# Reordered logits, routing, weight split and last-stage entry in a two-layer mixture-of-experts kernel, with one bias moved to TensorE

**Profiler page.** How to read it: one execution, slowest core, us unless ns; L and a number is a source line. 1 busy time by engine, 2 the same in 40 slices (tenths; PEclk the granted TensorE clock), 3 DMA queues, 4 the chain that set the end, 5 groups by cost and what they waited for, 6 DMA issues and landing times.

```text
span 803.5 us, 19370 instructions
## 1 busy us (share of the span) xinstructions
PE 724.2 (90%) x6270; PEld 536.8 (67%) x6270; DVE 547.2 (68%) x1096; ACT 405.3 (50%) x853; POOL 339.5 (42%) x346
## 2 busy tenths in 40 slices
PE   3989889989999899886999999999999978888898
PEld 1446677777775565565777667777777767666786
DVE  2696677676664675754776955587666678888854
ACT  2852266656654566233455223533433466666674
POOL 0000255545541771045663222245556367777500
PEclk9999999999999999988999999999999999999999
DMA  6920046656651445026553223456655334444311
GB/s 216 326 94 1 26 139 205 183 165 211 183 123 61 136 142 210 1 73 219 157 158 105 68 62 82 120 160 161 170 156 131 95 93 127 133 125 121 91 49 47
DMA packets 74651, 102.92 MB, mean 128 GB/s; under 512 B 12128, under 2 KB 60576, under 8 KB 73920
## 3 DMA queue, kind: packets, MB, share of 16 engines
q1 hardware_dynamic: 59968, 64.46, 25.3%
q0 software_dynamic: 13296, 36.32, 17.1%
q10 hardware_dynamic: 1296, 0.91, 0.3%
HBM read 69.47 MB, written 27.98 MB: 121 GB/s over the span
## 4 chain that ended last, share of the span: by engine, by line
PE 62%; DVE 13%; ACT 12%; issue 10%; DMA 2%; POOL 1%; DVEq 0%; SPq 0%; ACTq 0%; POOLq 0%
PE bank L669 6%; PE bank L671 5%; PE bank L670 5%; PE bank L685 5%; PE bank L703 5%; PE bank L705 5%; PE bank L704 5%; ACT W1f L1089 4%; PE bank L580 2%; PE bank L581 2%; DVE work L1570 2%; PE bank L582 2%; PE bank L648 2%; PE bank L594 2%; ACT W1f L1082 2%
## 5 line engine op out<-in xcount | busy, mean ns | idle before, releaser
L435 POOL DMA_INDIRECT xg<-in_x,gather_cond x71 | 80.7, 1137 | 156.1 <-DVE gather_cond L1295 87.7
L435 POOL DMA_INDIRECT xg<-cond_out,gather_ffn x78 | 75.6, 969 | 166.6 <-PE bank L648 111.8
L970 ACT ACTIVATE hb_hi<-bank 128x512 f16<-128x512 f32 (+1 forms) x149 | 73.4, 493 | 81.0 <-PE bank L685 81.0
L1388 DVE TENSOR_TENSOR hs<-bank,xT_sb 128x512 f32<-128x512 f32 x78 | 53.8, 690 | 50.9 <-PE bank L671 45.5
L703 PE MATMUL bank<-W2f,hb_hi 128*128 x312 | 85.6, 274 | 0.2 <-DVE hb_lo L1397 0.2
L704 PE MATMUL bank<-W2f,hb_lo 128*128 x312 | 85.6, 274 | 0.0
L705 PE MATMUL bank<-W2f,hb_hi 128*128 x312 | 85.6, 274 | 0.0
L685 PE MATMUL bank<-cf,hs 128*128 128x128 f32 x454 | 75.0, 276 | 8.4 <-DVE hb_lo L1397 8.1
L446 POOL DMA_INDIRECT We<-cond_experts_out,slot_cond x64 | 63.5, 992 | 39.9 <-DMA cond_experts_out<-yo 19.5
L830 PE MATMUL bank<-hidden 128*128 128x256 f16 x256 | 58.9, 277 | 19.9 <-DVE hidden L1588 19.9
L685 PEld LDWEIGHTS bank<-cf,hs 128*128 128x128 f32 x454 | 57.1, 143 | 25.9 <-DVE hs L1388 8.1
(11 more groups left out here) (235 smaller groups left out, 1977.3 us busy)
## 6 DMA issues: line engine op xcount, KB each, us to landing
ffn_experts_out<-yo SPq DMA_DIRECT2D x78, 128.0 KB
cond_experts_out<-yo SPq DMA_DIRECT2D x71, 128.0 KB
spare<-in_wexp SPq DMA_DIRECT2D x16, 512.0 KB, 4.0
W1f<-in_xT SPq DMA_DIRECT2D x8, 512.0 KB, 6.7
W1f<-in_wexp SPq DMA_DIRECT2D x8, 512.0 KB, 6.5
cond_out<-We SPq DMA_DIRECT2D x32, 128.0 KB, 2.4
We<-norms SPq DMA_DIRECT2D x8, 512.0 KB
spare<-in_x SPq DMA_DIRECT2D x32, 128.0 KB, 2.6
```

What stands on the lines that cost most here:

```text
L435: pool.indirect_dma_start(out=to, out_offset=None, in_=src, in_offset=bass.IndirectOffsetOnAxis(ap=idx[:, t:t + 1], axis=0),).then_inc(x_i ...
L970: nc.scalar.activation(f2(hb_hi[:, T % 2, 0:n // P]), o[:, 0:n], how).then_inc(hhi_done, 1)
```

**Timings so far.**

| | us |
|---|---|
| median of 3 runs (lowest, highest) | 804.97 (801.77, 805.11) |
| the profiled execution, its span | 805.48, 803.5 |
| busy: TensorE / VectorE / ScalarE / GpSimd | 724.2 / 547.2 / 405.3 / 339.5 |
| TensorE busy in 0 to 20 / 20 to 40 | 6.50 / 18.90 |
| TensorE busy in 300 to 390 | 75.78 |
| TensorE busy in 640 to 660 / 660 to 680 / 680 to 700 | 15.39 / 17.39 / 17.31 |
| VectorE busy in 680 to 700 | 17.64 |
| GpSimd in 680 to 732: mean of its low-part subtraction (L479) | 0.937 |

**Reference program.**

```python
# x: (4096, 256) after reshape; each mixture sends every token to its best 2 of 8 experts
shared = silu(xf @ w1) * (xf @ w3) @ w2
s = sigmoid(concat([xf, tf]) @ router_W);  idx = top_k(s + router_bias, 2)
x1 = (shared + sum_k gate_k * gelu(xf @ W1e[idx_k]) @ W2e[idx_k]) / 3          # "cond"
p = softmax(x1 @ Wr + br);  top_p, top_i = top_k(p, 2)
x = x + sum_k top_p_k * (relu(x1 @ W1[top_i_k] + b1) @ W2[top_i_k] + b2)        # "ffn"
w = scale * weight * y;  w = w * rsqrt(sum(w * w) + 1e-8);  z = w @ x           # "mix"
x = x + relu(z @ quant(V1).T + c1) @ quant(V2).T + c2                           # last layer
```

**Patch.**

- Logits: the first products wait for the router weights alone; the products of the condition and the norm sums come later in TensorE's program. Three small loads move to another queue, behind the early weights.
- ScalarE's function tables are loaded ahead by one-element activations.
- The register load of a tile's expert is done one tile earlier. The first cond tile is transposed before the last shared products.
- The ffn experts' weights are split in pieces of 256 columns, one a tile, not 1024 every fourth tile.
- Both halves' routing is laid out on other beats, and GpSimd's first 20 gathers of pairs go ahead of the first ffn gathers.
- Last stage: eight tiles, not five, are prepared among the ffn tiles, and the first three mixes are four tiles apart. c2 was added by GpSimd; now one product against a row pair (c2's high and low part) adds it in PSUM. The low part of the modulated tile is subtracted on VectorE, not on GpSimd.

```diff
...
+        for g in range(EARLY, NG - 2):
             beats += [("up", g, 0)] + ([("down", g - 1, 0), ("down", g - 1, 2)] if g > EARLY else [])
             beats += [("up", g, j) for j in range(1, SC)]
+        beats += [("up", NG - 2, j) for j in range(SC)] + [("down", NG - 3, 0), ("down", NG - 3, 2)]
         beats += [("up", NG - 1, 0), ("down", NG - 2, 0), ("up", NG - 1, 1), ("down", NG - 2, 2),
...
         shift_beat = [beat_of[(h + 1) * HT - 1] + 3 for h in range(HALVES)]
-        count_beat = [b + 4 for b in shift_beat]
-        onehot_beat = [[b + 5, b + 6, b + 6, b + 7] for b in shift_beat]
-        invert_beat = [[b + 6, b + 7, b + 7, b + 7] for b in shift_beat]
+        choose_at = [{1: 16}, {1: 5, 2: 5, 3: 16}]
+        count_at = [3, 4]
+        slots_at = [{3: 16}, {5: 4, 6: 4, 7: 16}]
+        onehot_at = [[4, 5, 6, 7], [8, 9, 10, 11]]
+        sum_at = [[5, 6, 7, 8], [9, 10, 11, 12]]
+        experts_at = [7, 12]
+        finish_at = [8, 13]
         IB = 2 * HT // BATCH_COLS
 
-        prep_step = {FT + 14 + 4 * t: t for t in range(AHEAD)}
+        prep_step = {FT + 13 + 3 * t: t for t in range(AHEAD + 3)}
 
         FIRST = 3
-        lead_step = {HALVES * FT - 5 + 2 * i: i for i in range(FIRST)}
+        lead_step = {HALVES * FT - 9 + 4 * i: i for i in range(FIRST)}
...
                 sp.dma_start(rW_f, rW).then_inc(rw_in, 16)
-                sp.dma_start(rWc_sb, rWc).then_inc(rw_in, 16)
-                sp.dma_start(condT, cond).then_inc(rw_in, 16)
+                sp.dma_start(rWc_sb, rWc).then_inc(cw_in, 16)
+                sp.dma_start(condT, cond).then_inc(cw_in, 16)
...
+                for t, w in ((c1_sb[:], c1), (c2_sb[:], c2.partition_broadcast(P)), (modul[:], modulation)):
+                    sp.dma_start(t, w).then_inc(late_in, 16)
...
-                        sp.wait_ge(w_lo, E + k - LS + 1)
+                        sp.wait_ge(w_lo, E + PIECES * (k - LS + 1))
...
-                    if s in lead_step:
-                        last_dma(lead_step[s])
...
-                def add_c2(t):
-                    pool.wait_ge(e_x1, t + 1)
-                    if t == 0:
-                        pool.wait_ge(quant_done, 2)
-                    if t >= X1B:
...
-                    nc.gpsimd.tensor_tensor(x1b[:, t % X1B, :], x1[:, t % 2, :], c2_sb[:], ALU.add).then_inc(e_x1b, 1)
...
-                def mod_lo(t):
...
-                    nc.gpsimd.tensor_tensor(xm_tok[:, t % RING, :, 1, :],
-                                            xm[:, t % 2, :].rearrange("p (q n) -> p q n", q=2),
-                                            xm_tok[:, t % RING, :, 0, :], ALU.subtract).then_inc(e_xmlo, 1)
...
-                combined = sorted(combine_beat)
-                for b in combined:
-                    if b < SHARED_BEATS:
-                        gather_pair(combine_beat[b])
+                for c in range(HT + RING):
+                    gather_pair(c)
                 for T in range(CT, CT + RING):
                     gather(T)
                 for s in range(HALVES * FT):
-                    if SHARED_BEATS + s in combine_beat:
-                        gather_pair(combine_beat[SHARED_BEATS + s])
+                    for c in range(HT + RING, NT):
+                        if SHARED_BEATS + s == max(beat_of[c - RING] + 1, SHARED_BEATS):
+                            gather_pair(c)
...
-                    if s - 1 in prep_step and prep_step[s - 1] >= AHEAD - 2:
+                    if s - 1 in prep_step and prep_step[s - 1] >= AHEAD + 1:
                         gather_z(prep_step[s - 1] + 2)
-                    if s in prep_step:
-                        add_c2(prep_step[s])
-                        mod_lo(prep_step[s])
-                for s in range(NT):
+                for s in range(FIRST, NT):
                     if s + AHEAD + 2 < NT:
                         gather_z(s + AHEAD + 2)
-                    if s + AHEAD < NT:
-                        add_c2(s + AHEAD)
-                        mod_lo(s + AHEAD)
...
+                    if g == 1:
+                        pe.wait_ge(consts_in, 16)
                     if g:
                         pose_logits(g - 1)
+                    if g == 3:
+                        cond_logits()
+                    if g == 6:
+                        spread_logits()
...
-                for u in range(GT):
-                    shared_down(EARLY - 1, u)
+                shared_down(EARLY - 1, 0)
+                shared_down(EARLY - 1, 1)
...
-                    e = held[T] = load_expert(T)
+                    e = held[T]
...
+                held[0] = load_expert(0)
+                pose_x(0)
+                shared_down(EARLY - 1, 2)
+                shared_down(EARLY - 1, 3)
...
-                    if s < CT:
+                    if 0 < s < CT:
                         pose_x(s)
                     if 0 <= s - 1:
                         up(s - 1)
+                    if 0 < s < CT:
+                        held[s] = load_expert(s)
...
+                    if s < HALVES * FT:
+                        held[CT + s] = load_expert(CT + s)
...
+                    MM(o, ch[:, H_ONES:H_ONES + P], c2_h[:, 0, :], start=True, stop=False)
                     for fc in range(FC):
-                        MM(o, u_hi[:, pr, fc, tok], V2_q[:, fc, :], start=(fc == 0), stop=False)
+                        MM(o, u_hi[:, pr, fc, tok], V2_q[:, fc, :], start=False, stop=False)
...
-                act.wait_ge(rw_in, 48)
+                act.wait_ge(rw_in, 16)
                 nc.scalar.activation(f2(rW_hi), f2(rW_f), ACT.Copy).then_inc(rw_split, 1)
-                act.wait_ge(side_in, 32)
-                nc.scalar.activation(cIsq, cI, ACT.Square)
-                nc.scalar.activation(Wsq, Wc_f, ACT.Square).then_inc(sq_done, 1)
-                nc.scalar.activation(WT_hi[:], Wc_f, ACT.Copy).then_inc(wt_hi, 1)
...
+                def load_table(how, use):
+
+                    nc.scalar.activation(junk[0:1, use:use + 1], junk[0:1, 0:1], how)
+
...
-                    if n < E:
-                        act.wait_ge(we_in[n], 16)
...
-                    else:
-                        k = n - E
...
+                def weights_high(i):
+
+                    k, cols = i // PIECES, slice(i % PIECES * 256, (i % PIECES + 1) * 256)
+                    if i % PIECES == 0:
...
+                    if i == 0:
+                        act.wait_ge(w_lo, E)
+                    if k == E:
+                        act.wait_ge(w_lo, E + GATES_END)
+                    nc.scalar.activation((W1f, W2f)[k // E][:, 0, k % E, cols], late_stage[:, k % LS, cols],
+                                         ACT.Copy).then_inc(w_hi, 1)
...
+                take_logT(NG - 2)
...
+                act.wait_ge(ones_done, 2)
+                load_table(ACT.Sigmoid, 1)
+                act.wait_ge(z_ready, 1)
+                nc.scalar.activation(r_cond["score"], r_cond["sel"], ACT.Sigmoid).then_inc(s_ready, 1)
+                load_table(ACT.Silu, 2)
                 act.wait_ge(w2_in, 16)
                 nc.scalar.activation(f2(w2_hi), w2_f, ACT.Copy).then_inc(shw_hi, 1)
-                act.wait_ge(z_ready, 1)
-                nc.scalar.activation(r_cond["score"], r_cond["sel"], ACT.Sigmoid).then_inc(s_ready, 1)
-                act.wait_ge(small_in, 16 * 7)
+                act.wait_ge(small_in, 16 * 4)
...
+                    if n == E:
+                        norm_squares()
...
+                act.wait_ge(nrm_sum, 1)
+                nc.scalar.activation(nrm[:], nrm[:], ACT.Sqrt).then_inc(root_done, 1)
+                load_table(ACT.Gelu, 3)
+                shared_result((EARLY - 1) * GT)
+                shared_result((EARLY - 1) * GT + 1)
...
+                    if s == CT:
+                        load_table(ACT.Silu, 4)
+                    if 1 <= s <= 2 * E * PIECES:
+                        weights_high(s - 1)
...
+                            load_table(ACT.Exp, 5 + h)
                             act.wait_ge(c_shift, h + 1)
                             nc.scalar.activation(r_half["score"], r_half["sel"], ACT.Exp).then_inc(c_exp, 1)
+                            if h == 0:
+                                load_table(ACT.Silu, 7)
...
-                    if s + AHEAD < NT:
-                        mod_hi(s + AHEAD)
...
+                    if s + AHEAD < NT:
+                        mod_hi(s + AHEAD)
...
+                    if g == 5:
+                        dve.wait_ge(consts_in, 16)
+                        dve.wait_ge(cl_done, 1)
+                        TT(cond_logit, bank[3][0:BATCH, 0:E].unsqueeze(1).to_broadcast([BATCH, NT, E]),
+                           cf[0:BATCH, C_OWN:C_OWN + NT].unsqueeze(2).to_broadcast([BATCH, NT, E]),
+                           ALU.mult).then_inc(cl_spread, 1)
...
+                def weights_low(i):
+                    k, cols = i // PIECES, slice(i % PIECES * 256, (i % PIECES + 1) * 256)
```

(185 more changed lines are left out.)

64 lines of the change are left out of this document (21 added, 43 removed).

**Estimate beforehand.** TensorE was taken to bound the expert stages, waiting for other engines where the change acts. Gains of 13, 5, 6, 6 and 6 us, together 36, less some 2 for smaller instructions, gave 771 us, between 758 and 788.

**Effect.** Run time went down by 5.8%.

The changed kernel takes 758.73 us (median of 4 runs, 756.51 to 760.04) against 805.04 us: the ratio is 0.9422, with a 95% interval from 0.9396 to 0.9448. That is 46 us less. The profiled execution spans 756.3 us against 803.5.

The account below looks back on a forecast made before the run.

Parts of the forecast that it names:

- the pace of the last stage: Last stage: without GpSimd's two additions VectorE speeds up, the step falls to 4.5 us, saving 13 us over some 19 steps.
- the logits: Kernel start: first logits need only the router weights, not the condition's load that TensorE awaits for 8.0 us; saves 6 us.
- the cond experts: Cond experts' up products: 9.4 us lost to late low parts; weight pieces of 256 should give back 6 us.
- the routing with the entry to the ffn experts: Entry to the ffn experts and both halves' routing: TensorE idles 14 us of 90; should give 6 us.
- the entry to the last stage: Start of the last stage: three more tiles prepared ahead and mixes spread wider should save 5 us.
- The strongest way to slower: Last stage: VectorE's 0.9 us instructions slow by themselves, low part costs 25 us, time 812 us; chance of slower 0.04.

**Why the prediction was right in direction and size, and where its steps failed.**

The forecast was 771 us between 758 and 788, some 34 us faster. Measured were 758.7 us, 46 us faster, at the very edge of the range. Faster was right. The forecast added up five gains: the pace of the last stage, the entry to it, the logits, the cond experts, and the routing with the entry to the ffn experts. The first and the fourth had the right mechanism, the fourth at half its size. The fifth was near in size, but by other means than it said. The second and the third failed. That the sum still came so near is in part luck: some 8 us that didn't come at the logits and at the entry to the last stage were made up by 6.6 us more in the cond experts and by gains that had no term.

**The main cause, the last stage: right.** The step there was held by VectorE, and VectorE by GpSimd. Before, two of VectorE's 256-column instructions took 0.988 and 0.941 us in a step of 5.2 us, where one with an input in PSUM took 0.411. After c2's addition and the low part's subtraction left GpSimd, they take 0.418 and 0.417, and the step is 4.50 us, as forecast (4.39 plus 0.11 for the product that adds c2), with TensorE busy all the time from 650 to 700 us. The 5.2 us were a mean: before, most steps took 6.17 and 4.39 us in turn, since TensorE's up products take two tiles at a time and waited once for both. The last 26 steps took 131.2 us before and 117.0 after, nearly the whole gain of the stage, which fell from 162.3 to 147.7 us: forecast 13 us, measured 14.6.

That it was GpSimd's arithmetic and not the shorter chain between the engines was shown by putting two additions a step on GpSimd whose results nobody reads: the two VectorE instructions grew to 0.79 and 0.78 us, most second steps to 5.61 us, and the kernel took 770.4 us, 12 us more. By the Trainium skill, "SBUF — State Buffer", section "SBUF: two separate sides", VectorE and GpSimd take turns at one pair of ports, held for a whole instruction, and a VectorE instruction with both inputs in SBUF needs the pair against a GpSimd operation that reads SBUF. The trace agrees: both stretched instructions read two tiles in SBUF, and the one with an input in PSUM stayed at 0.41 us beside them. Not every such meeting costs VectorE: before, a 512-column subtraction of two tiles in SBUF (the hidden layer's low part) took 0.68 us beside GpSimd's subtraction and 0.69 without it.

The forecast blamed both of GpSimd's operations alike. In the trace of before, only c2's addition overlaps the two slow instructions; the subtraction runs beside others, of which one grew by 0.08 us (0.56 against 0.48). So c2's addition is the likely source of the whole gain; no run took away only one of the two.

The strongest way to slower was that these 0.9 us belonged to VectorE's instructions themselves, so that the subtraction would cost it 0.94 us a step. It takes 0.417: refuted. The trace of before had refuted it already: in the last steps, where GpSimd adds nothing any more, the first of the two takes 0.43 us.

**The cond experts: right mechanism, half the size.** Forecast were 6 us, from 9.4 us of TensorE's waits for low parts in 18 waits that fitted the 16 chunks of 1024 weight columns. The stage gained 12.6. With whole chunks alone put back the kernel took 770.0 us, 11 us more, of which 9.3 fell in this stage. The term was mis-sized because it gave the pieces only two thirds of the waits, and because it left the register load out: with the load alone put back the stage took 2.6 us more, although the whole time of 760.1 us can't be told from 758.7. TensorE's waits in the stage were there to be read: 9.4 us for low parts and 1.9 us on its own issue, 11.3 in all.

**Routing and the entry to the ffn experts: near in size, wrong in means.** Forecast were 6 us out of TensorE's idle time. With the old beats, layouts and gather order put back the kernel took 766.8 us, 8 us more. But the idle time at the entry stayed: one wait of 6.3 us before, one of 5.8 after. In the stretch between the expert stages, 5.0 of the 7.1 us won are TensorE's busy time: the same products ran at a mean granted clock of 0.98 instead of 0.94. The fall is seen in the trace of before: after TensorE had stood still for 2.8 us, up to 323.6 us, the clock was 0.72 of full speed in the mean from 324 to 330 us, partly the lower of its two levels (1.2 and 2.4 GHz), and 256-column products took 0.42 us instead of 0.27. The forecast had counted the wait and not what the clock loses behind it.

**The logits: failed.** The step said that TensorE waits 8.0 us for the condition's load, that the first logits need only the router weights, and that this saves 6 us. The wait was real, but the first logits didn't hang on it: without it, TensorE waits 7.8 us for VectorE's low part of the first tokens. With the condition's products alone put first again, the first logits started at 8.6 us, and the kernel took 757.1 us, the same within the measurement. In the changed kernel the first logits did start 9.4 us earlier than before, but the shared products behind all logits only 3.2 (2.0 to 5.1 by the profiles of the other kernels with the new start). The second and third blocks of tokens land at 10.6 and 12.7 us in both kernels, and in the changed one the DMA engines are 96% busy from 10 to 20 us: for these blocks the loads decide, so an early first product meets the next wait. What won the time that was won wasn't isolated. The traces show VectorE starting its first low part of the tokens at 6.41 us instead of 15.85, without the norm sums ahead of it.

**The entry to the last stage: failed.** Three more tiles prepared ahead and mixes spread wider were to save 5 us. With five tiles and the old spacing put back the kernel took 757.9 us, a ratio to the kernel before of 0.9436 against 0.9422: no gain that can be seen in intervals of about 2 us to either side.

The undone parts sum to some 32 us of 46 (12, 11 and 8, and 1 for the register load that is within the scatter). The rest, among it 2.6 us of the first shared stage, for which the forecast had no term, wasn't taken apart.

**What to carry to other kernels.**

When an instruction of VectorE is twice as slow as another of the same size, look at what GpSimd does in those moments, and look for the same instruction at a moment when GpSimd does nothing: a small operation given to an "idle" engine can cost the bound engine as much again. Take a stage's waits at their full sum, by row, before guessing a share, and count what the clock loses after a wait of some microseconds. A wait that is removed saves something only if the next input also comes earlier.

**What the runs showed of the hardware that was not expected.**

GpSimd's addition cost VectorE about its own length or more, even with no data in common, and the loss was spread over two instructions. In the kernel before, c2's addition took 0.98 us; the two VectorE instructions beside it took 0.99 and 0.94 us, and the third started 1.78 us after the first, where it starts after 0.67 us in the kernel after when nothing else holds it: 1.1 us lost. With the idle additions, the first of a step took 0.75 us and the third instruction started 1.54 us after the first: 0.87 us lost. The second idle addition of a step fell beside other instructions and cost far less: the one of them with two inputs in SBUF that overlaps its end took mostly 0.49 or 0.50 us instead of 0.48. GpSimd's indirect DMAs beside the same instructions left them at 0.42 us in the kernel after.
